# A decoder layer on one core: order of the inverse norms, of the mean squares, and of the weighting of the last steps

### What does this kernel compute?

```python
k = _l2norm(x @ Wk)
v = x @ Wv
q = _l2norm(x @ Wq)                       # unit length per token
path_w = jax.nn.softmax(x @ pw_w + pw_b, axis=-1)
neural_update = jax.nn.gelu(v @ nm_w1 + nm_b1, approximate=False) @ nm_w2 + nm_b2

def step(carry, inp):
    ...
    upd_n = (surprise > SURPRISE_THR).astype(x.dtype)
    nS = nS + upd_n * (nu_t - nS) * 0.1
    ...
    out_t = pw_t[:, 0:1] * out_f + pw_t[:, 1:2] * out_s + pw_t[:, 2:3] * nS
    ...
of = out.astype(jnp.float32)
of = of * jax.lax.rsqrt(jnp.mean(of * of, axis=-1, keepdims=True) + RMS_EPS)
out = (of * norm_w).astype(out.dtype)
return out @ Wo
```

### What does the change do?

In `memory_inputs` VectorE makes four inverse norms, where it made two, before it reads the path logits' bank, and one more right behind the logits; the one that follows the first copy of the values is now the sixth, and two are left for the end of the list. In `recurrence` GpSimd's weighting covers 56 steps, where it covered 48: the first 48 in one pass, and steps 48 to 55 in a second pass of the same operations, which waits until the outputs of those steps have been added. `memory_output` weights 8 steps, where it weighted 16. In `memory_output` TensorE computes the mean squares of all 16 tiles behind the outputs of the first four tiles; before, each group of four mean squares stood behind the outputs of its own four tiles, and the last one ahead of them.

```diff
--- before.py
+++ after.py
@@ -286,8 +286,8 @@
                 ps = bank[place[(what, c, n)] % NBANK][:, :]
                 tok = slice(n * BW, (n + 1) * BW)
                 if what == "pw":
-                    unit_length(0)
-                    unit_length(1)
+                    for i in range(4):
+                        unit_length(i)
 
                     filled(dve, ("pw", 0, 0))
                     ps = ps[:, 0:3 * TT].rearrange("p (i j) -> p i j", j=3)
@@ -297,6 +297,7 @@
                     link(dve.tensor_reduce(pws[:, :, 0:1], pwx[:, :, :], AX.X, ALU.max))
                     dve.tensor_tensor(pwx[:, :, :], pwx[:, :, :], pws[:, :, 0:1].broadcast_to((P, TT, 3)),
                                       ALU.subtract).then_inc(logits, 1)
+                    unit_length(4)
                     continue
                 filled(dve, (what, c, n))
                 if what == "xT":
@@ -305,10 +306,10 @@
                     dve.tensor_copy(X[:, 0, :, 0, :, 16 * n:16 * n + 16].rearrange("p c s t -> p t c s"),
                                     ps.rearrange("p (t c s) -> p t c s", c=8, s=4)).then_inc(freed["dve"], 1)
                     if n == 0:
-                        unit_length(2)
+                        unit_length(5)
                 else:
                     dve.tensor_copy(KQ[:, 0 if what == "Wk" else 1, tok], ps).then_inc(freed["dve"], 1)
-            for i in range(3, 2 * NBK):
+            for i in range(6, 2 * NBK):
                 unit_length(i)
             dve.wait_ge(alpha, 3)
             link(dve.tensor_reduce(pws[:, :, 1:2], pwx[:, :, :], AX.X, ALU.add))
@@ -596,20 +597,22 @@
                 if n == 11:
                     level_near()
 
-            early = HEAD // CH
             pool.wait_ge(pb_loaded, 32)
-            pool.wait_ge(r_added, early + 1)
-            for m in range(2):
-                out = path_rows(X, m, 0, HEAD)
-                weighted = pool.tensor_tensor(out, out, weight_rows(PB, m, 0, HEAD), ALU.mult)
-            link(weighted)
-            pool.tensor_tensor(path_rows(X, 0, 0, HEAD), path_rows(X, 0, 0, HEAD), path_rows(X, 1, 0, HEAD), ALU.add)
-            pool.wait_ge(sur_kept, HEAD)
-            gain, keep = (by_row(x)[:, :, 0:HEAD] for x in (A[:, 1, :], KQ[:, 0, :]))
-            link(pool.tensor_scalar(gain, A[:, 0, :].rearrange("p (s b) -> p b s", b=NB)[:, :, 0:HEAD], 0.7, 0.1, ALU.is_gt, ALU.mult))
-            link(pool.tensor_scalar(keep, gain, -1.0, 1.0, ALU.mult, ALU.add))
-            pool.memset(keep[:, :, 0:1], 0.0)
-            pool.tensor_tensor(gain, gain, by_row(NU[:, :])[:, :, 0:HEAD], ALU.mult)
+            for lo, hi in ((0, HEAD - 8), (HEAD - 8, HEAD)):
+                pool.wait_ge(r_added, hi // CH + 1)
+                for m in range(2):
+                    out = path_rows(X, m, lo, hi)
+                    weighted = pool.tensor_tensor(out, out, weight_rows(PB, m, lo, hi), ALU.mult)
+                link(weighted)
+                pool.tensor_tensor(path_rows(X, 0, lo, hi), path_rows(X, 0, lo, hi), path_rows(X, 1, lo, hi), ALU.add)
+                pool.wait_ge(sur_kept, hi)
+                gain, keep = (by_row(x)[:, :, lo:hi] for x in (A[:, 1, :], KQ[:, 0, :]))
+                link(pool.tensor_scalar(gain, A[:, 0, :].rearrange("p (s b) -> p b s", b=NB)[:, :, lo:hi], 0.7, 0.1,
+                                        ALU.is_gt, ALU.mult))
+                link(pool.tensor_scalar(keep, gain, -1.0, 1.0, ALU.mult, ALU.add))
+                if lo == 0:
+                    pool.memset(keep[:, :, 0:1], 0.0)
+                pool.tensor_tensor(gain, gain, by_row(NU[:, :])[:, :, lo:hi], ALU.mult)
 
         @block.tensor
         def _(pe):
@@ -927,7 +930,7 @@
             link(add_own(NCH - 1, 3 * P + 64))
 
 
-HEAD = NS - 16
+HEAD = NS - 8
 by_row = lambda x: x.rearrange("p (b s) -> p b s", s=NS)
 path_rows = lambda X, m, lo, hi: X[:, m, :, 2, :, lo:hi]
 weight_rows = lambda PB, k, lo, hi: PB[:, k, :].rearrange("p (c s t) -> p c s t", c=8, s=4)[:, :, :, lo:hi]
@@ -1016,11 +1019,10 @@
             pe.wait_ge(wo_ok, 1)
             for n in range(NBK):
                 pe.wait_ge(summed, n + 1)
-                if n == NBK - 1:
-                    means(n)
                 outputs(n)
-                if n < NBK - 1:
-                    means(n)
+                if n == 0:
+                    for x in range(NBK):
+                        means(x)
 
         @block.scalar
         def _(act):
```

### What did one profiled run look like?

The page is one execution under the profiler, slowest core; times in us unless marked ns, Lnnn a source line. Parts: engine busy times, 40 slices in busy tenths (PEclk is TensorE's granted clock), DMA queues, the critical chain, the costliest instruction groups (busy, mean ns, idle before and its releaser), DMA issues. The chain is left out here.

```text
span 1271.8 us, 30523 instructions
## 1 busy us (share of the span) xinstructions
PE 1069.4 (84%) x11096; PEld 804.2 (63%) x11096; DVE 782.1 (61%) x1769; ACT 573.0 (45%) x1695; POOL 615.9 (48%) x781
## 2 busy tenths in 40 slices
PE   5993788888775289999999999999719999999993
PEld 3451566667654266666666666666618888888883
DVE  1368665446555667787787777777564454444445
ACT  1442111111111178888888888888502222222222
POOL 2232977667561158777777777786456000000000
PEclk8976676857755689999999999999659999999997
DMA  3002000000103140000000000000900000000001
GB/s 99 1 1 2 2 2 2 3 2 3 68 2 104 46 122 19 17 25 17 17 24 18 17 23 19 17 17 2 99 0 1 1 1 1 1 0 0 1 1 66
DMA packets 64701, 27.19 MB, mean 21 GB/s; under 512 B 45425, under 2 KB 64177, under 8 KB 64241
## 3 DMA queue, kind: packets, MB, share of 16 engines
q1 hardware_dynamic: 64624, 26.13, 9.6%
HBM read 19.80 MB, written 2.12 MB: 17 GB/s over the span
## 5 line engine op out<-in xcount | busy, mean ns | idle before, releaser
L1410 POOL TENSOR_TENSOR E<-E,RI 128x512 f32<-128x512 f32 x256 | 263.6, 1040 | 100.2 <-DVE RI L1475 99.8
L1329 PE MATMUL psU<-AT,Z 128*64 128x256 f32 x1024 | 138.6, 391 | 6.9 <-DVE x L1471 6.0
L1980 DVE TENSOR_TENSOR up_early<-up_early,e 128x512 f32<-128x512 f32 (+1 forms) x68 | 46.8, 688 | 155.6 <-PE e L1894 147.5
L1947 ACT ACTIVATE up_early<-e 128x512 f32<-128x512 f32 (+1 forms) x68 | 40.6, 598 | 214.6 <-PE e L1894 214.6
L1502 POOL MEMSET ln3eps<- 128x1 f32 x1 | 0.1, 98 | 276.8 <-POOLq L1870 276.8
L1340 DVE COPY AT<-psA 128x512 f32<-128x512 f32 x128 | 88.5, 692 | 59.6 <-PE psA L1316 57.3
L1910 PE MATMUL e<-down_parts,HH 128*128 128x256 f32 (+1 forms) x544 | 108.9, 283 | 0.7 <-DVE HL L1959 0.7
L1894 PE MATMUL e<-XTH,UH 128*128 128x512 f32 (+1 forms) x256 | 101.1, 395 | 1.7 <-PEq L1649 1.6
L1894 PE MATMUL e<-XTH,UL 128*128 128x512 f32 (+1 forms) x256 | 100.3, 392 | 0.0
L1894 PE MATMUL e<-XTL,UH 128*128 128x512 f32 (+1 forms) x256 | 99.7, 389 | 0.0
L1316 PEld LDWEIGHTS psA<-ident,E 64*128 64x128 f32 x2048 | 73.5, 138 | 32.9 <-issue 22.7
(11 more groups left out here) (340 smaller groups left out, 3258.2 us busy)
## 6 DMA issues: line engine op xcount, KB each, us to landing
x_tok<-in_x_dram SPq DMA_DIRECT2D x2, 2048.0 KB, 8.3
XX<-x SPq DMA_DIRECT2D x64, 64.0 KB, 2.0
CC<-in_ctx_dram SPq DMA_DIRECT2D x64, 64.0 KB, 2.2
up_late<-in_L_ffn_w_up_dram SPq DMA_DIRECT2D x6, 512.0 KB, 8.4
F<-path_weights_rows SPq DMA_DIRECT2D x2, 1024.0 KB, 6.1
down<-in_L_ffn_w_down_dram SPq DMA_DIRECT2D x1, 2048.0 KB, 8.7
out_dram<-x SPq DMA_DIRECT2D x4, 512.0 KB, 4.2
neural_weights<-path_weights_rows SPq DMA_DIRECT2D x1, 1024.0 KB, 4.8
```

Source lines behind the costliest of these rows:

```text
L1329: mm = pe.matmul(rows(psU, d)[:, :], Z[:, qa % 2, jb, h * HD:(h + 1) * HD], AT[:, (a + d) % RA, jb, :], start=ha == 0 and jb == 0, stop=ha ...
L1410: pool.tensor_tensor(E[:, k % RE, :, :], E[:, k % RE, :, :], RI[:, k % RE, :].unsqueeze(2).broadcast_to((P, 2, NKEY)), ALU.mult).then_inc( ...
L1947: act.activation(SG[0:rows(c), c % 2, :], bk[2 * (c % 2)][P - rows(c):P, :], ACT.Silu).then_inc(sg_ok, 1)
L1980: dve.tensor_tensor(h, SG[0:rows(c), c % 2, :], bk[2 * (c % 2) + (c < NC)][0:rows(c), :], ALU.mult)\
```

### How fast was the old version?

| | |
|---|---|
| median of 3 runs | 1275.23 us (1274.71 to 1280.89) |
| the profiled execution | 1273.98 us |
| its span | 1271.8 us |
| granted TensorE clock, mean | 0.867 |
| PE (TensorE) busy | 1069.4 us, 84% |
| DVE (VectorE) busy | 782.1 us, 61% |
| POOL (GpSimd) busy | 615.9 us, 48% |
| ACT (ScalarE) busy | 573.0 us, 45% |

### What was predicted before the run?

The prediction took VectorE to set the end in two stretches, the inputs and output stages. Its terms, 10.6 + 4.2 - 0.3 = 14.5 us gained, gave 1260.7 us, with a range of 1256.0 to 1266.5.

### What happened to the run time?

The edit saved 1.7% of the run time.

The changed kernel took 1255.06 us (median of four, 1252.31 to 1262.99) against 1275.57 for the kernel before, a ratio of 0.9834 with a 95% interval of 0.9803 to 0.9865. A second series of four executions gave 1259.88 us against 1277.51, a ratio of 0.9866 (0.9851 to 0.9882), and lies inside the range.

The account below looks back on a forecast made before the run.

Parts of the forecast that it names:

- The main cause of the gain: Inputs stage: inverse norms moved into VectorE's gaps of 7.69 and 2.93 us close both, gaining 10.6 us.
- the term for the output stage: Output stage: an earlier scan and mean squares behind four tiles only gain 3.0 to 4.8 us, taken as 4.2.
- The start: Output stage: VectorE's three operations up to the scan, 3.7 us, take about 1.9 at half the columns, gaining 1.8 us.
- The piece from there to the root of the mean squares: Output stage: TensorE begins near 401.2, four tiles take 3.7 us, then 32 short instructions; ready near 411.3 to 413, was 416.0.
- The loss charged to the overlap: Recurrence's end: GpSimd's eight steps beside the last chunk, about 4.3 us, end level with VectorE at 391.3; 0.3 us lost.
- The strongest way to a slower kernel: Recurrence granted clock 0.60 instead of 0.72 over 180 us: 30 us at most, 1291 us; chance of slower 0.02.

### Why the direction was right and the size too small

**The main cause of the gain.** Two waits of VectorE in the inputs stage, 7.69 us ahead of the path logits and 2.93 us ahead of the first value copy, are filled with inverse norms that stood at the stage's end. The stage lasted 107.9 to 108.5 us in four profiled executions with the new order, and 119.0 to 119.4 us in four with the old one. With this reordering alone the kernel took 1265.62 us against 1277.51, 12.1 us less (10.1 to 14.2), out of 17.1 us for the whole change in the same series. The prediction took 10.6 us for it, the stage lost 10.7 in the first profile after, and the mechanism was right: three more norms ahead of the value copies delayed the later copies (to 83.4 us from 80.2) without holding up TensorE or ScalarE, whose last activation ended at 104.8 us, before VectorE's 108.8.

**The step that failed** is the term for the output stage, put at 4.2 us with bounds of 3.0 to 4.8. The stage lost 4.9 us in one profiled execution of the changed kernel (42.20 to 37.35) and 7.9 us in the other (42.20 to 34.26). The term has two parts.

The start: with half the columns the scan begins 1.7 us earlier (1.8 was forecast), and the scan itself went from 5.36 to 4.82 us, which was not counted, so TensorE's first output came 2.2 us earlier.

The piece from there to the root of the mean squares: the prediction had four tiles of outputs and then the mean squares of all 16 tiles in it, and got 10.1 to 11.8 us. It was wrong in the price and in the clock. It took 0.25 us for each of the 32 short instructions at the lower clock level, 1.2 GHz; all 32 took 6.83 us there, 0.21 each, and the trace of the kernel before already had eight in 1.71 us. And it let the clock stay low for most or all of the piece, as in the one profile it had. The profiled executions show:

| order of the mean squares | from first output to root, us | granted clock in it | product, us | clock rose behind the first output, us |
|---|---|---|---|---|
| old, kernel before, two executions | 13.03 and 12.84 | 0.68 and 0.69 | 8.9 | 8.4 and 8.0 |
| old, with the inverse norms reordered | 12.92 | 0.68 | 8.8 | 8.2 |
| old, with GpSimd's second pass alone | 10.55 | 0.84 | 8.9 | 3.3 |
| new, changed kernel, first series | 10.43 | 0.50 | 5.2 | 16.2, behind the root |
| new, changed kernel, second series | 7.38 | 0.73 | 5.4 | 3.3 |
| new, the only part of the change | 7.29 | 0.73 | 5.3 | 3.7 |
| new, with sixteen dummy matmuls on TensorE beside the scan | 7.15 | 0.75 | 5.4 | 3.6 |

The product of time and clock is the work in microseconds at 2.4 GHz. It is 8.8 to 8.9 us in the old order and 5.2 to 5.4 in the new one, whatever the clock. The new order thus takes about 3.6 us of full-speed work from ahead of the root, and what that is worth depends on the clock granted in both executions. With the clock low all through, the piece took 10.43 us, where the prediction's price gave 11.8. Had the clock risen where it did in the profile of before, the piece would have taken about 9.5 us, an estimate from the rows (8.4 us at 0.50 do 4.2 us of the 5.3, and 1.1 are left), where the prediction had 10.1. Where it rose early, 7.38 us were measured, 2.7 us under the lower bound of 10.1. In three of the four traces with the new order it rose early. "TensorE: Matmul & The Clock Gate" in the Trainium skill, section "What's actually happening", says that the level follows how busy TensorE has been and that its monitor runs free of the kernel's start, so that the moment of the rise varies. The two traces of the changed kernel agree on the moment: the same instructions took 10.43 and 7.38 us. How the level followed the work isn't as plain in them: in the first it stayed low for 16 us in which TensorE was busy without a gap.

**How much of the miss this explains.** The median of the first series, 1255.06 us, lies 5.6 us below the forecast and 0.94 below its range. The output stage gave 0.7 us more than forecast in the one execution of that series that was profiled, and 3.7 us more in the second series. An early rise in the unprofiled executions would be enough to cross the edge of the range, but not to give the whole 5.6 us. Whether they had one isn't known, and the rest would have to lie in the stages that scatter by themselves, told below. That the second series ended at 1259.88 us, 0.8 us from the forecast, is in part luck: the kernel before took 1277.51 us there and not the 1275.23 from which the forecast started, and the change was worth 17.1 us, not 14.5.

**The loss charged to the overlap** at the end of the recurrence, 0.3 us, is not in the traces. GpSimd's second pass took 4.8 us, from 378.85 to 383.69, and VectorE's last addition ended at 383.45; from the first step of the last chunk to the stage's end it was 12.65 us before and 12.69 after.

**The stages that the prediction left alone** moved by up to 4.7 us, while the range allowed 4.7 below the forecast and 5.8 above. Over eight profiled executions of six kernels the recurrence lasted 271.8 to 278.2 us, 271.8 and 275.1 of them the same unchanged kernel. The experts came in three lengths: 358.4 us at a granted clock of 0.94, 360.4 to 360.5 at 0.93 and 363.3 at 0.92; the changed kernel had both the shortest and the longest. The first profile of before has the shortest recurrence of the eight, so a comparison with it makes the recurrence of every other kernel look longer. The account of the two traces of the changed kernel against it closes:

| stage, us against the first profile of before | changed kernel, first series (span 1261.3) | changed kernel, second series (span 1254.9) |
|---|---|---|
| inputs | -10.7 | -11.2 |
| recurrence | +2.9 | +4.7 |
| output | -4.9 | -7.9 |
| cross attention | -0.7 | -0.5 |
| experts | +2.8 | -2.0 |
| sum | -10.5 | -16.9 |

The inputs and the output stage give 15.5 and 19.1 us, against 14.8 forecast for them (14.5 with the loss charged to the overlap). In the second series the whole change is worth 17.1 us (15.1 to 19.0), which these two stages cover. In the first it measured 21.2 us (17.2 to 25.1).

**The strongest way to a slower kernel**, a recurrence granted 0.60 where it had 0.72, didn't come: over the same 180 us of it the clock was 0.72 before, and 0.71 and 0.73 in the two traces of the changed kernel. But it scattered by 6.4 us, and its granted clock alone doesn't order its lengths: 271.8, 274.7 and 276.5 us all came at 0.66.

**What stays open.** The two fastest executions, 1252.3 and 1252.7 us at a mean clock of 0.877, left no trace, so where their last 4 us went isn't known; that the clock gave them is argued from that mean only. Other kernels show the same pairing: of twelve executions of the kernel with GpSimd's second pass alone, five took 1268.9 to 1270.1 us at a mean clock of 0.868 to 0.876, and seven 1274.1 to 1276.6 us at 0.864 to 0.869. It is also open whether the clock rises earlier in the output stage because of the change. It rose 8.0 to 8.4 us behind the first output in all three traces with neither the new order of the mean squares nor GpSimd's second pass, and 3.3 to 3.7 us behind it in four of the five that have one or both. In the fifth it rose only after 16.2 us. That is too few to tell it from chance. Nor is it known whether 32 short instructions in a row hold the clock down: the old order never had more than 16 in a row there, and kept the higher level up to the root once it had it, while in the three traces of the new order with an early rise the clock fell again 0.1 to 0.6 us ahead of the root, before the last mean squares were made.

### What carries over to other kernels?

Where an engine waits for a result while it still has work of the same block to do, move that work into the gap. It was worth the gap's full length here, because what it delayed had slack of its own: read that slack from the other engines' last instruction in the stage. Where TensorE's chain is a few microseconds long and begins after idle time, size it as work at full speed divided by a granted clock, once with 0.5 and once with the highest clock seen, and carry both ends into the range. Take the price of an instruction at the lower clock from a row at that clock, not from twice the price at the higher one. Take stage lengths from more than one execution before a range of half a per cent is set around their sum.

### What did the runs show of the hardware beyond that?

A VectorE operation on two tiles of SBUF took longer beside GpSimd. The 128x32 product that makes the path weights took 0.19 us before the change, with GpSimd idle, and 1.82 us after it, when its new place in time lay beside three GpSimd operations on SBUF tiles (91.56 to 99.13 us). It was 1.82 us in all four traces with the new order and 0.19 us in all four without. The two timelines, of VectorE before, and of VectorE and GpSimd after:

```profile
109.64 0.19 DVE L316 SCALAR_TENSOR_TENSOR pw<-pwx,pws 128x32 f32<-128x32 f32 x1
```

```profile
91.56 7.57 POOL L166 TENSOR_TENSOR F<-F,x 128x1024 f32<-128x1024 f32 x3
...
97.36 1.82 DVE L317 SCALAR_TENSOR_TENSOR pw<-pwx,pws 128x32 f32<-128x32 f32 x1
```

"SBUF — State Buffer" in the Trainium skill, section "SBUF: two separate sides", says that the two engines share one pair of ports as an exclusive lock, and that a VectorE operation with two inputs in SBUF needs this lock against a GpSimd operation that reads SBUF. The trace agrees: the small product ended at 99.18 us, next to GpSimd's end at 99.13. The two operations just ahead of it, with one input each, took 0.19 and 0.26 us beside the same GpSimd work, as they did before the change without it (0.20 and 0.26). But one input doesn't spare every operation: in the kernel before, a 128x512 scaling of one tile (L280) took 2.56 us beside this GpSimd work and 0.42 us later on, so the wait has in part changed its place and is not all new.

TensorE's clock was up while the engine idled, and down when the work came. With sixteen dummy matmuls ahead of the outputs it rose to 1.00 some 5.7 us behind the start of the first dummy, stayed there through 2.43 us without work, and fell to 0.50 within 0.3 us of the first output. The eight instructions of the outputs took 3.61 us, as with no dummies at all (3.75 and 3.61 us), against 1.97 us for eight of the same kind at 1.00 in the kernel with GpSimd's second pass alone.

The clock can also stay low under work without a gap: in the profiled execution of the changed kernel in the first series it stayed at 0.50 for 16 us behind the first output, with TensorE busy all that time, and in the second series it fell from 1.00 to 0.50 between two mean squares, 0.6 us ahead of the root.
